# A four-layer graph network on one core: node sums on 128 partitions, norms loaded as rows, work cut in two column halves, and a later tile fetch in the SyncE program

**Profile.** One profiled execution on the slowest core, in us unless ns is written; L12 is line 12 of the kernel. 1 busy time (PEld: TensorE's weight loads), 2 busy tenths in 40 slices (PEclk: granted clock), 3 DMA queues, 4 the chain that ended last, 5 costly groups with the idle time before them and its releaser, 6 DMA issues. The chain is left out here.

```text
span 5932.4 us, 124784 instructions
## 1 busy us (share of the span) xinstructions
PE 3690.5 (62%) x25719; PEld 2402.5 (40%) x25720; DVE 3771.8 (64%) x15337; ACT 978.9 (17%) x2602; POOL 2818.5 (48%) x3351
## 2 busy tenths in 40 slices
PE   3655555555555555559267777575777777567776
PEld 1434434334444444433145555423555544222222
DVE  8866666679999999946355555425666664433332
ACT  1000000011111111100022222203444430000000
POOL 0677777746666666617877777402333320000000
PEclk9999999975555555559577777697888875588878
DMA  1111111154444444448189898873666655276766
GB/s 39 33 33 29 33 29 33 38 131 118 117 118 118 118 117 117 116 57 298 46 238 259 258 259 256 190 295 105 194 190 190 193 159 120 71 282 277 312 247 249
DMA packets 900117, 902.10 MB, mean 152 GB/s; under 512 B 333618, under 2 KB 802546, under 8 KB 899697
## 3 DMA queue, kind: packets, MB, share of 16 engines
q1 hardware_dynamic: 589292, 684.66, 37.0%
q0 software_dynamic: 92464, 100.07, 8.5%
q10 hardware_dynamic: 218240, 115.91, 6.7%
HBM read 642.18 MB, written 257.97 MB: 152 GB/s over the span
## 5 line engine op out<-in xcount | busy, mean ns | idle before, releaser
L589 POOL DMA_INDIRECT F<-p_d,srci x832 | 830.3, 998 | 221.9 <-issue 191.0
L543 POOL DMA_INDIRECT slots<-small x782 | 808.5, 1034 | 231.6 <-issue 231.6
L580 POOL DMA_INDIRECT F<-y_d,NR x832 | 805.9, 969 | 222.3 <-issue 191.6
L1812 PE MATMUL ps<-WK,xb 128*128 128x512 bf16 (+3 forms) x2100 | 519.6, 375 | 116.4 <-DVE rest L1206 45.0
L1075 DVE SCALAR_TENSOR_TENSOR WK<-WK,ps 128x128 f32<-128x128 f32 x1407 | 482.4, 343 | 65.9 <-PE ps L1737 59.9
L1756 PE MATMUL ps<-WK 128*128 128x64 f32 x1664 | 408.3, 427 | 137.2 <-issue 103.7
L1680 PE MATMUL ps<-WK 25*128 25x25 f32 x1564 | 342.3, 384 | 236.3 <-DVE WK L893 236.3
L1737 PE MATMUL ps<-WK 128*128 128x128 bf16 x1407 | 185.8, 309 | 446.5 <-DVE WK L1080 446.5
L1966 PE MATMUL ps<-F,WK 128*128 128x64 bf16 x4224 | 406.7, 221 | 85.1 <-DVE WK L1057 37.8
L1680 PEld LDWEIGHTS ps<-WK 25*128 25x128 f32 x1564 | 336.8, 327 | 261.5 <-DVE WK L893 134.4
L1756 PEld LDWEIGHTS ps<-WK 128*128 128x128 f32 x1664 | 370.4, 328 | 159.5 <-issue 159.4
(11 more groups left out here) (385 smaller groups left out, 7650.2 us busy)
## 6 DMA issues: line engine op xcount, KB each, us to landing
WK<-A_sd SPq DMA_DIRECT2D x125, 832.0 KB, 7.8
WK<-A_sd SPq DMA_DIRECT2D x125, 768.0 KB, 7.7
WK<-dlrow_d SPq DMA_DIRECT2D x624, 128.0 KB, 3.2
A_sd<-WK SPq DMA_DIRECT2D x804, 64.0 KB
WK<-A_ds SPq DMA_DIRECT2D x50, 832.0 KB, 7.9
h_d<-WK ACTq DMA_DIRECT2D x208, 192.0 KB
WK<-h_d SPq DMA_DIRECT2D x208, 192.0 KB, 3.7
g_d<-WK POOLq DMA_DIRECT2D x208, 192.0 KB
```

The costliest lines, as they stand in the source:

```text
L543: nc.gpsimd.indirect_dma_start(out=slots, out_offset=bass.IndirectOffsetOnAxis(ap=idx[0:lanes, b, k:k + 1], axis=0), in_=rec[0:lanes, b, k ...
L580: nc.gpsimd.indirect_dma_start(out=l_y[:, n % 4, k, :], out_offset=None, in_=table, in_offset=bass.IndirectOffsetOnAxis(ap=yidx[:, n * H + ...
L589: nc.gpsimd.indirect_dma_start(out=pgr[:, n % 3, k, :], out_offset=None, in_=p_d, in_offset=bass.IndirectOffsetOnAxis(ap=srci[:, n * H + k ...
L1812: last = nc.tensor.matmul(ps[0:rows, c, 0:c_w], lhs, rows_in[:, j % 5, c_at - at:c_at - at + c_w], start=begin, stop=end)
```

**Timings so far.**

| | before |
|---|---|
| median of 3 runs | 5925.73 us (5921.33 to 5926.1) |
| the profiled execution: its time; its span | 5934.07 us; 5932.4 us |
| PE, DVE, POOL, ACT busy, share of the span | 62%, 64%, 48%, 17% |
| mean granted TensorE clock, share of full speed | 0.759 |
| DMA | 902.10 MB, mean 152 GB/s |
| stage d's 208 loads of rows | issued from 3976.4 to 4823.3 us of the span |
| from the start of `bnt` (line 1407) to the end of the span | 5129.8 to 5932.4 us |

**Task.**

```python
edge_index = jnp.stack([src, dst])
deg = jnp.maximum(segment_sum(ones, dst, 3125), 1.0)
x = _layernorm(x + L0(edge_type, edge_index, x, ...))       # means by relation, a matrix for each relation
x = _layernorm(x + L1(x, edge_index, ...))                  # messages of edges, batch norms over nodes and edges
x = _layernorm(x + L2(x, src, dst, deg ** -0.5, norm_t, ...))
x = _layernorm(x + L3(edge_index, x, ...))

# L2, of which the change touches most
def _bn(x): return (x - mean(x, 0)) * rsqrt(var(x, 0) + EPS)
def _conv(x, src, tgt, norm, W):
    agg = x + segment_sum(x[src], tgt, n)
    return norm * agg @ W
def _biconv(x): return _conv(x, src, dst, norm, W_out) + _conv(x, dst, src, norm_t, W_back)
h = _bn(relu(x)); h = _biconv(h); h = _bn(relu(h)); h = _biconv(h); return x + h

# the end of L1
agg = segment_sum(h2, rows_src, n)
t = relu(_bn(concatenate([h2[:n], agg], -1) @ W_transfer + b_transfer, g2, be2))
out = relu(t @ W_lin + b_lin); return relu(_bn(out, g3, be3))

# L3
aggregated = relu(segment_sum(x[src], dst) @ w1.T + b1); return x + relu(aggregated @ w2.T + b2)
```

**Change tried.**

- SyncE fetches its half of tile n - 16 in the step in which it loads the rows of step n; before it was tile n - 14. ScalarE's half stays at n - 14.
- The sums of products 2 to 5 stay on 128 partitions: one multiplication by the node norm takes them from PSUM to SBUF, on all 128 partitions, and the dense product behind has its weights twice, on partitions 0 to 63 and 64 to 127, so that TensorE adds the two parts. The node's own features are added in PSUM by 25 transposes on TensorE behind the first round of each of these products. Product 6 is copied on 128 partitions in the same way, and the two terms of the transfer product become one term of 128 rows, with `transfer_h + transfer_a` for the one part.
- Node norms are worked out early from the degree, stored to HBM, and loaded with the other norms as rows on 128 partitions behind stage d.
- The sum of a batch norm comes from the copy out of PSUM, by its accumulator, and the subtraction of the mean goes into the pass for the squares.
- Copies, dense products and transposes around the stages are cut in two column halves with a signal for each.

```diff
+AHEAD = 2
-        def tile_rows(eng, half, i, held):
-            first = 4 * i - FETCH
+        def tile_rows(eng, half, i, held, lag):
+            first = 4 * i - lag
-            m, m4, _ = stage_of(i, b, FETCH, MT)
+            m, m4, _ = stage_of(i, b, lag, MT)
             if m is not None:
                 wait_count(eng, S("d_sc"), m - 3)
-                x, x4, xi = stage_of(i, b, FETCH - 7, MR)
+                x, x4, xi = stage_of(i, b, lag - 7, MR)
...
-                fetch_tiles(sp, 0, i, b, rows, held)
+                fetch_tiles(sp, 0, i, b, rows, held, FETCH + AHEAD)
-            tile_steps(sp, rows_d, MT + FETCH)
+            tile_steps(sp, rows_d, MT + FETCH + AHEAD)
...
+            def halves(source, op):
+                for end, h in zip(AB, HS):
+                    after(dve, source + end)
+                    last = op(h)
+                    if end:
+                        link(last)
+                return last
...
+            def summed(source, o, src, bias):
+                for k, (end, v) in enumerate(zip(AB, VS)):
+                    if source:
+                        after(dve, source + end)
+                    link(V.scalar_tensor_tensor(out=o[:, v], in0=src[:, v], scalar=bias, in1=zc.to_broadcast([D, v.stop - v.start]),
+                                                op0=ALU.add, op1=ALU.max, accum_out=col(11 + k)))
             def bn(tag, X, o, g, be, relu):
-                link(V.tensor_reduce(col(0), X[:, vl], AX.X, ALU.add))
+                link(V.tensor_tensor(col(0), col(11), col(12), ALU.add))
                 link(V.tensor_scalar(col(0), col(0), 1.0 / N, None, ALU.mult))
-                link(V.tensor_scalar(X[:, vl], X[:, vl], col(0), None, ALU.subtract))
-                link(V.scalar_tensor_tensor(out=o[:, vl], in0=X[:, vl], scalar=1.0, in1=X[:, vl], op0=ALU.mult, op1=ALU.mult,
+                link(V.scalar_tensor_tensor(out=o[:, vl], in0=X[:, vl], scalar=col(0), in1=X[:, vl], op0=ALU.subtract, op1=ALU.mult,
                                             accum_out=col(1)))
...
-            mark(V.tensor_copy(NT_[1].rearrange("p (b d) -> p b d", d=D), sm25.unsqueeze(2).to_broadcast([P, NB, D])), "norm_rep")
-            after(dve, "norm_ps")
-            link(V.tensor_copy(i0row, psF))
...
+            summed("", FT[1], FT[0], 0.0)
             for k, (q, w) in enumerate(((2, "y1"), (4, "y2"))):
                 bn(f"bnh{k}", FT[1], FT[2], None, None, False)
...
                 after(dve, f"hN{k}")
-                for j, (row, o) in enumerate(((i0row, FT[3]), (o0row, FT[4]))):
+                for j, (row, o) in enumerate(((nrow, FH[3]), (trow, FH[4]))):
                     split(q + j, NT_[0])
-                    sums_of(q + j, o, FT[5])
-                    link(V.tensor_tensor(o, o, FT[2], ALU.add))
-                    mark(V.tensor_tensor(o, o, row, ALU.mult), f"agg{q + j}")
-                after(dve, w + "_ps")
+                    dve.wait_ge(S("pr_mm"), (q + j + 1) * PH)
+                    for end, h in zip(AB, HS):
+                        mark(V.tensor_tensor(o[:, h], psH[:, h], row[:, h], ALU.mult), f"agg{q + j}{end}")
...
+            act.wait_ge(S("d_sc"), MT)
+            act.wait_ge(S("norm_out"), 16)
+            act.dma_start(nrow[:, 0:N], norm_d[:, 0:N].to_broadcast([P, N])).then_inc(S("rows_in"), 16)
+            act.dma_start(trow[:, 0:N], A["normt"].to_broadcast([P, N])).then_inc(S("rows_in"), 16)
...
                 def all_rounds(exact):
                     rounds(0, True, False, exact)
+                    if 2 <= q < 6:
+                        for k in range(NB):
+                            nc.tensor.matmul(psT(k), NT_[0][:, k * D:(k + 1) * D], ident[:], start=False, stop=False)
                     with pe.Fori(1, NB // PB - 1) as i:
...
-            after(pe, "agg")
-            mm("t_ps", [(wt["transfer_h"], FT[4]), (wt["transfer_a"], FT[5])])
-            after(pe, "bnt")
-            mm("lin_ps", [(wt["lin"], FT[2])])
+            mm("t_ps", [(wt2["transfer_h"], FH[4])], source="agg")
+            mm("lin_ps", [(wt["lin"], FT[2])], source="bnt")
...
-                product(q + 1)
-                after(pe, f"agg{q + 1}")
-                mm(f"y{k + 1}_ps", [(wt[f"W{w}_out"], FT[3]), (wt[f"W{w}_back"], FT[4])])
+                product(q + 1, f"agg{q}")
+                mm(f"y{k + 1}_ps", [(wt2[f"W{w}_out"], FH[3]), (wt2[f"W{w}_back"], FH[4])], source=f"agg{q + 1}")
```

More of the change, by code:

```diff
@@ L90 @@
         "Q_ps", "DT_ps", "scale_ps", "PN_ps", "QN_ps", "accb", "s_ps", "R_ps", "sW_ps", "gramT", "GW_ps", "Mc_ps", "wc2_ps",
-        "RN_ps", "h2_ps", "accd", "accd_ps", "t_ps", "lin_ps", "ln1_ps", "ln1T_ps", "norm_ps", "hN0_ps",
+        "RN_ps", "h2_ps", "accd", "accd_ps", "t_ps", "lin_ps", "ln1_ps", "ln1T_ps", "hN0_ps",
         "y1_ps", "hN1_ps", "y2_ps", "ln2_ps", "ln2T_ps", "h128_ps", "up_ps", "ln3_ps",),
 }
+TWO = {"vector": ("ln0", "ln0T", "agg", "bnt", "ln1", "bnh0", "agg2", "agg3", "bnh1", "agg4", "agg5", "ln2", "m3", "h128"),
+       "tensor": ("i0_ps", "acc0_ps", "root_ps", "ln0T_ps", "P_ps", "o0_ps", "Q_ps", "DT_ps", "s_ps", "R_ps", "sW_ps", "h2_ps",
+                  "accd_ps", "t_ps", "lin_ps", "ln1T_ps", "y1_ps", "y2_ps", "ln2T_ps", "h128_ps", "up_ps")}
+STEPS = {e: tuple(n + end for n in names for end in (("_a", "") if n in TWO.get(e, ()) else ("",))) for e, names in STEPS.items()}
 def wait_count(eng, sem, n):
@@ L232, in build @@
         p_d = dram("p_d", [NP, D])
+        norm_d = dram("norm_d", [1, NP])
         pg_d = dram("pg_d", [MR * P, H * D])
@@ L260, in build @@
         zerob = sb("zerob", [P, BANK], bf16)
-        wts = sb("wts", [D, len(WEIGHTS), D])
+        wts = sb("wts", [P, len(WEIGHTS), D])
         prm = sb("prm", [D, len(PARAMS)])
-        w1T = sb("w1T", [D, 2 * D])
+        w1T = sb("w1T", [P, 2 * D])
         w2T = sb("w2T", [2 * D, D])
@@ L423, in build @@
         psH = ps[:, 0:7, :].rearrange("p b n -> p (b n)")[:, 0:NP]
+        FH = [F[:, k * NP:(k + 1) * NP] for k in range(6)]
+        nrow, trow = RW[:, 0:NP], RW[:, NP:2 * NP]
         psN = ps[:, 0:4, :].rearrange("p b n -> p (b n)")[:, 0:NB * D]
@@ L430, in build @@
         gram_u = m512[:]
-        wt = {n: wts[:, k, :] for k, n in enumerate(WEIGHTS)}
+        wt = {n: wts[0:D, k, :] for k, n in enumerate(WEIGHTS)}
+        wt2 = {n: wts[:, k, :] for k, n in enumerate(WEIGHTS)}
         pr = {n: prm[:, k:k + 1] for k, n in enumerate(PARAMS)}
@@ L434, in build @@
         PAD = slice(N, NP)
+        HS = [slice(at, at + w) for at, w in HALF]
+        VS = [slice(0, 3 * BANK), slice(3 * BANK, N)]
+        AB = ("_a", "")
         def z_of(j):
@@ L481, in block_at, with fetch_tiles @@
             return flat[:, bass.ds(at * P, ASIZE)].rearrange("o (p c) -> (o p) c", c=NP)[:, 0:P]
-        def fetch_tiles(eng, half, i, b, rows, held):
+        def fetch_tiles(eng, half, i, b, rows, held, lag):
             if b == 0:
-                tile_rows(eng, half, i, held)
-            m, m4, _ = stage_of(i, b, FETCH, MT)
+                tile_rows(eng, half, i, held, lag)
+            m, m4, _ = stage_of(i, b, lag, MT)
             if m is not None:
                 wait_count(eng, S("d_sc"), m - 3)
-                x, x4, xi = stage_of(i, b, FETCH - 7, MR)
+                x, x4, xi = stage_of(i, b, lag - 7, MR)
                 if rows and x is not None:
@@ L610, in _ @@
             sp.dma_start(typ_c, A["typ_c"]).then_inc(S("ids"), 16)
-            for ap, name in ((wts[:], "weights"), (prm[:], "params"), (w1T[:], "w1T"), (w2T[:], "w2T"), (b1c[:], "b1")):
+            for ap, name in ((wts[0:D], "weights"), (wts[D:P], "weights_u"), (prm[:], "params"), (w1T[0:D], "w1T"), (w1T[D:P], "w1T"), (w2T[:], "w2T"), (b1c[:], "b1")):
                 sp.dma_start(ap, A[name]).then_inc(S("wts_in"), 16)
@@ L1149, in ln, with affine @@
                 link(V.reciprocal(stat[:, 1, :], stat[:, 1, :]))
-                mark(V.tensor_tensor(blocks(o), blocks(o), spread(1), ALU.mult), tag)
+                if tag == "ln3":
+                    mark(V.tensor_tensor(blocks(o), blocks(o), spread(1), ALU.mult), tag)
+                    return
+                for end, bs in zip(AB, (slice(0, 12), slice(12, NB))):
+                    mark(V.tensor_tensor(blocks(o)[:, bs], blocks(o)[:, bs], spread(1)[:, bs], ALU.mult), tag + end)
             def ln_T(tag, o):
+                after(dve, tag + "T_ps_a")
+                mark(V.tensor_copy(o[:, HS[0]], psF[:, HS[0]]), tag + "T_a") if tag == "ln0" else link(V.tensor_copy(o[:, HS[0]], psF[:, HS[0]]))
                 after(dve, tag + "T_ps")
-                link(V.tensor_copy(o, psF))
+                link(V.tensor_copy(o[:, HS[1]], psF[:, HS[1]]))
                 mark(V.memset(o[:, PAD], 0.0), tag + "T")
-            def affine(tag, m, var, g, be, s_, t_):
-                mark(V.tensor_scalar(var, var, 1.0, None, ALU.mult), tag + "_var")
+            def halves(source, op):
[5 more added lines that the diff above has]
```

(126 more changed lines are left out.)

21 lines of the change are left out of this document (6 added, 15 removed).

**Predicted.** The prediction took chains, not one engine, to bound the kernel: TensorE waiting for rows in stage d, then dependent full-width steps. Terms 75 + 41 + 11 + 10 + 20 + 36 = 193 us gave 5733 us, range 5685 to 5800.

**Effect.** The edit saved 3.9% of the run time.

| | before | after |
|---|---|---|
| median of 4 runs | 5923.53 us (5920.96 to 5926.1) | 5692.09 us (5689.67 to 5698.83) |
| profiled execution: time; span | 5934.07; 5932.4 us | 5691.79; 5690.3 us |

The ratio is 0.9612 (95% interval 0.96 to 0.9624), 231.4 us less. The two spans differ by 242.1 us, since the profiled execution before was itself 10.5 us over its median, and the traces divide that at two marks, the first load of rows in stage d (3976.4 us before, 3958.6 after) and the copy of that stage's sums (5098.2 and 4986.0): 17.8 us are gained ahead of the first, 94.4 between them, 129.9 behind the second.

What follows compares the result with a forecast made beforehand.

Steps and rivals of the forecast that it cites:

- Stage d: TensorE's 110.9 us wait for h_d rows should nearly vanish with the earlier fetch; two thirds counted, 75 us.
- The transfer product: Dense product of the transfer: its time halves, a gain of 11 of 21.76 us.
- The copy and two additions between products: Products 2 to 5, between a product and its multiplication: these go, 2.84 + 3.49 + 3.49 = 9.8 us each.
- The norm rows: Norm rows lose 4.50 + 3.48 us and the passes ahead of them, 10 us.
- A batch norm: Four batch norms lose a pass of 3.40 us and a subtraction estimated at half of it, 20 us together.
- Products 2 to 6 as a whole: About 44 us for products 2 to 5, 5 more at product 6, 8 given back for transposes: net 41 us.
- The transposes: The 25 transposes fall where the loads of A set the pace; 8 us given back for them.
- Halves: A copy of 3.5 us hides one half behind TensorE in some 20 places on the path, 36 us.
- The way to a slower time: Earlier rows crowd g_d fetches, so scatters wait; transposes hold back loads of A: near 5930 us, chance of slower 0.02.

**Why the prediction was right, and where its sum was short.**

**The main cause.** Two gains that add up: the later fetch in SyncE's program, alone, took 90 us (5947.56 to 5857.61 on one chip), and the rest of the change, alone, 147 us (to 5800.88). The change as a whole took 231.4 us, 5923.53 to 5692.09; 5733 us had been forecast, with 5685 to 5800 as the range. The direction held, and so did most of the mechanisms. The sum was 193 us, 38 short, mainly because it had no term for TensorE's clock. By the traces matmuls at a higher clock are worth about 50 us in stage d and 31 us in the dense products behind it; against that, TensorE's idle time in stage d and the products with A gave less than was counted.

**Stage d was put at 75 us of 110.9 us of waits, and gave 94.** SyncE issues the rows of a step only behind a fetch that waits for a scatter, and with the fetch two tiles back the waits for rows were to go. They did: from 110.9 us to none, while the wait for VectorE's sums grew from 33.7 to 73.0 us and 20.7 us of idle time without a visible wait came up. So TensorE's idle time, which the 75 us stood for, fell by only 45 us from the first load of rows to the copy of the stage's sums. The other 50 us are shorter matmuls, of the same number: while rows are loaded the granted clock rose from 0.86 to 0.93 and the mean of the 192-column matmul fell from 269 to 249 ns (times the clock, 231 and 232 ns). That the 75 us came so near is in part luck: one size was too large, and a gain that was not counted made up for it. In the kernel with the fetch alone the clock is 0.93 and the mean 249 ns; in the kernel with all but the fetch 0.86 and 268 ns. So the clock belongs to the fetch and not to the chip or the day. The Trainium skill says the same in "TensorE: Matmul & The Clock Gate", section "HAM oscillation — how this bites in real kernels": waits for transfers between bursts send the array back to half speed, and the next burst starts there. The trace agrees: before, the clock is 1.00 from 4312 to 4318 us, a wait of 2.05 us for rows follows, and it is 0.50 from 4318 to 4324; in the changed kernel it is 1.00 in all of this. The waits here are shorter than the 3 to 5 us of the page's example, 2.5 us at the longest.

**The transfer product was put at half of 21.76 us, 11 us, and fell by 16; the two dense products behind products 3 and 5 and two of the fourth layer were counted at nothing.** The two behind products 3 and 5 took 21.59 us each at a granted clock of 0.50, behind 13.55 us of idle time; now they take 12.5 us at 0.87, behind 4.25 us. The first product of the fourth layer fell from 11.03 to 5.64 us, the second from 7.78 to 5.58. By the clock alone that is 5.2 + 18.0 + 5.4 + 2.2 = 31 us. Two things act here, the idle time and the 128 rows. Putting products of zeros into the waits of the unchanged kernel brought these two to 10.95 us and the first of the fourth layer to 5.63, with the old operands on 64 rows, all at 1.00: work just ahead is enough. In the changed kernel, though, the two still begin at 0.50 behind 4.25 us of idle time and go up to 1.00 in their course, and with the overlap of the halves taken away they do so again (12.4 us behind 4.4). The transfer product of the kernel before, on 64 rows, stayed at 0.50 for all of its 21.59 us though only 3.65 us of idle time lay ahead of it, and none of the 19 dense products on 64 rows that were at 0.50 in the two traces rose. So by the traces the 18 us of these two hang on the doubled weights with their 128 rows. No run tested it with 64 rows in the changed kernel, and why the clock stays down on 64 rows is not shown. The Trainium skill has the rule in "TensorE: Matmul & The Clock Gate", Part 1: half speed is the default state and activity releases it. The products on 128 rows agree with it; the one on 64 rows does not, with 21.59 us of work at 0.50.

**The passes taken off were sized well.** The copy and two additions between products were put at 9.8 us a time; the gap between products 4 and 5 fell from 14.7 to 5.3 us. The norm rows were put at 10 us, and 11 us of steps (5203.0 to 5214.0 us before) are gone. A batch norm was put at 5 us; from the end of the copy with bias to the reciprocal of the one behind the transfer it fell from 9.8 to 4.5 us. Products 2 to 6 as a whole were put at 41 us net and gave 31: 7.6 in the two pairs, 9.3 ahead of each of the two dense products and 4.7 behind product 6.

**The transposes, 25 in each of products 2 to 5 for the node's own features, were put at 8 us given back, and cost 16 to 20.** The step that failed is that they "fall into a stretch in which the loads of A set the pace". Leaving them out shortened the stretch behind stage d from 704.3 us (707.6 on the same chip) to 688.1. About 3.5 us of the 5.7 that 25 of them take lay on the path in each of four products, 14.1 us together; the loads of A hid only the rest.

**Halves were put at 36 us for the whole kernel; they are worth that behind stage d alone.** With the halves kept and their overlap taken away the stretch behind stage d alone took 36.8 us more, some 32 of it from copies and products that stand one behind the other again and some 5 from the clock; with what lies ahead of stage d the ratio went from 0.9612 to 0.9718, which is 63 us. How much lies ahead of stage d stays open between about 8 and 22 us: the start of stage d moves by 14 us between kernels whose code ahead of it is the same.

**The way to a slower time did not occur.** The earlier loads of rows did not crowd the fetches: TensorE's waits for g_d grew from 2.0 to 5.2 us, in two places. The transposes, which were to hold back the loads of A for as long as the passes saved, took back a part: the two pairs of products became 7.6 us shorter with them and 21.8 us without.

**What to carry to other kernels.**

When a wait of TensorE goes, price the work behind it at the clock that it will then get, not at the duration in the old trace: a dense product at a granted clock of 0.50 took half as long with work just ahead of it (21.59 and 10.95 us), and on 128 rows it rose out of 0.50 by itself, which those on 64 rows did not. Where a queue issues loads and also waits for consumers, look at which of its waits holds the next load back; moving one fetch two steps back was worth 90 us with no work removed. A pass moved from VectorE to TensorE isn't free even in a stretch that also waits for loads: 25 transposes of 5.7 us cost 3.5 us a product here. Leave such a pass out once and measure the stretch.

**What the runs showed of the hardware that was not expected.**

- In the traces of the two kernels 19 float32 dense products on 64 rows began at a granted clock of 0.50 or fell to it, and all stayed there to their end, up to 21.59 us; products on 128 rows that began at 0.50 went up to 1.00 in their course (12.5 us for 28 matmuls, 6.9 and 7.8 us for 14).
- Behind products 3 and 5 TensorE starts nothing for 4.2 to 4.4 us in all but one place, even when the next instruction waits for nothing: the products of zeros began 4.39 us behind the last round, with "issue" as the reason, and behind product 6 they began after 1.59 us. In the changed kernel the first half of the sums was ready 2.4 us before the dense product began, so this half gave nothing there. Without the transposes the dense product behind product 3 began after 1.85 us, and that behind product 5 after 4.27. Why the places differ stays open.
- Contracting over 128 partitions takes no longer than over 64: 14 float32 matmuls took 5.64 us with 128 rows and 5.63 with 64, both at a granted clock of 1.00.
- From 1400 to 2500 us the trace of the kernel before shows a granted clock of 0.50 and all others 1.00, yet the busy time of TensorE there is the same (585.5 us for 3397 matmuls, 586.1 for 3401 in the changed kernel). So a recorded clock is to be checked against the durations of the matmuls under it, as was done above.
